# Layer 1 key norms by a quadratic form, and layer 2 self attention with spread keys and values

### Which function is being tuned?

```python
def _L1_xattn_ref(text, features, Wq_w, Wq_b, Wk_w, Wk_b, fn_w, qn_w, kn_w):
    features_n = rmsnorm(features, fn_w)           # 2048 x 512
    Q = jnp.einsum('btd,fd->btf', text, Wq_w) + Wq_b
    K = jnp.einsum('bsd,fd->bsf', features_n, Wk_w) + Wk_b
    Q = rmsnorm(Q, qn_w)
    K = rmsnorm(K, kn_w)
    scores = jnp.einsum('btf,bsf->bts', Q, K) * scale
    attn = jax.nn.softmax(scores, axis=-1)
    attended = jnp.einsum('bts,bsf->btf', attn, features_n)

def _L2_attn_ref(hidden_states, wq, wk, wv, wo):   # 32 heads of 16, 8 key heads
    q = (hidden_states @ wq.T).reshape(b, s, N_HEADS, HEAD_DIM).transpose(0, 2, 1, 3)
    k, v = ...                                     # 8 heads, each used by 4 query heads
    q = q * cos[None, None] + _rotate_half(q) * sin[None, None]
    k = k * cos[None, None] + _rotate_half(k) * sin[None, None]
    scores = jnp.einsum('bhqd,bhkd->bhqk', q, k) / math.sqrt(HEAD_DIM)
    final = jnp.where(allowed, scores, NEG)        # causal
    attn = jax.nn.softmax(final, axis=-1)
    out = jnp.einsum('bhqk,bhkd->bhqd', attn, v)
    return out @ wo.T
```

### What was edited?

In layer 1 cross attention the squared norm of a key row is computed from the context row f as f M f + f l + b b, where M is the product of the scaled key weights with themselves and l is twice the bias through those weights. M is symmetric, so only the blocks on and above the diagonal are computed, those above it doubled. Per tile TensorE multiplies the context by the triangle, and VectorE scales it, adds l and takes the row's product sum with the context row. The queries move ahead of the key tiles.

In layer 2 self attention the keys are turned once and spread into eight blocks of 128 columns, in each of which only one key head's 16 rows are not zero, so one product with a contraction of 128 gives four heads' scores. The values are spread likewise, and the products accumulate into a transposed output. The rows of the output weights are loaded in the matching order. Each step divides its probabilities by their sum before they are turned, and on VectorE this comes ahead of the next step's mask. The `ahead` unit numbered 20 moves in front of the scores, and the last step has none.

```diff
--- before.py
+++ after.py
...
-        self.rows = [stage[:, 2048 + 512 * j:2560 + 512 * j] for j in range(4)]
+        self.rows = [stage[:, 2048 + 512 * j:2560 + 512 * j] for j in range(2)]
+        self.line, self.waste = stage[:, 3072:3584], stage[:, 3584:4096]
+        self.form = self.wk
...
@@ -815,20 +817,34 @@
             for o in range(DC):
                 last = pe.transpose(k.ps(c)[:, o * P:(o + 1) * P], self.wk[:, o, c * P:(c + 1) * P], k.ident)
             last.then_inc(p.fill(f"wkn{c}"), 1)
+        for c in range(DC):
+            pe.wait_ge(*p.drained(f"wkn{c}"))
+        for i in range(DC):
+            pe.wait_ge(*p.room(f"form{i}"))
+            for c in range(DC):
+                last = pe.matmul(k.ps(i)[:, i * P:D], self.wkn[:, c, i * P:(i + 1) * P], self.wkn[:, c, i * P:D], start=c == 0, stop=c == DC - 1)
+            last.then_inc(p.fill(f"form{i}"), 1)
+        self.ln_pe(pe, p)
+        pe.wait_ge(*p.drained("bkT"))
+        pe.wait_ge(*p.room("line"))
+        for c in range(DC):
+            last = pe.matmul(k.ps(5), self.bkc[:, c:c + 1].broadcast_to([P, P]), self.wkn[:, c, :], start=c == 0, stop=c == DC - 1)
+        last.then_inc(p.fill("line"), 1)
+        pe.wait_ge(*p.drained("ln"))
+        pe.wait_ge(*p.room("q"))
+        self.project(pe, k.ps(6), self.wq, D).then_inc(p.fill("q"), 1)
         pe.wait_ge(*context_loaded(k))
+        for i in range(DC):
+            pe.wait_ge(*p.drained(f"form{i}"))
         for t in range(KT):
             pe.wait_ge(*p.room(f"k{t}"))
-            self.project(pe, k.ps(4 + t % 2), self.wk, D, src=k.ctxT[:, :, t * P:(t + 1) * P]).then_inc(p.fill(f"k{t}"), 1)
-            if t == 1:
-                self.ln_pe(pe, p)
-            if t == 3:
-                pe.wait_ge(*p.drained("ln"))
-                pe.wait_ge(*p.room("q"))
-                self.project(pe, k.ps(6), self.wq, D).then_inc(p.fill("q"), 1)
-            if t == 5:
+            for i in range(DC):
+                last = pe.matmul(k.ps(4 + t % 2)[:, i * P:D], k.ctxT[:, i, t * P:(t + 1) * P], self.form[:, i, i * P:D], start=i == 0, stop=i == DC - 1)
+            last.then_inc(p.fill(f"k{t}"), 1)
+            if t == 2:
                 pe.wait_ge(*p.drained("q"))
                 self.turn(pe, k.ps(6), self.q, DC).then_inc(p.fill("qT"), 1)
-            if t == 7:
+            if t == 5:
                 self.pe_second(pe)
         pe.wait_ge(*p.drained("q2T"))
...
@@ -891,11 +906,15 @@
         for c in range(DC):
             act.wait_ge(*p.filled(f"wkn{c}"))
             act.activation(self.wkn[:, c, :], k.ps(c), ACT.Copy).then_inc(p.drain(f"wkn{c}"), 1)
-        for t in range(KT):
-            if t == 2:
-                self.ln_act(act, p)
-            act.wait_ge(*p.drained(f"k{t}"))
-            act.activation(self.rows[t % 4], self.rows[t % 4], ACT.Square, accum_out=self.k_ssq[:, t:t + 1]).then_inc(p.mark(f"ksq{t}"), 1)
+        for i in range(DC):
+            act.wait_ge(*p.filled(f"form{i}"))
+            own, rest = slice(i * P, (i + 1) * P), slice((i + 1) * P, D)
+            if i < DC - 1:
+                act.activation(self.form[:, i, rest], k.ps(i)[:, rest], ACT.Copy, scale=2.0)
+            act.activation(self.form[:, i, own], k.ps(i)[:, own], ACT.Copy).then_inc(p.drain(f"form{i}"), 1)
+        self.ln_act(act, p)
+        act.wait_ge(*p.filled("line"))
+        act.activation(self.line, k.ps(5), ACT.Copy, scale=2.0).then_inc(p.drain("line"), 1)
...
         self.ln_dve(v, p)
+        k.link(v.tensor_tensor_reduce(out=self.waste, in0=self.bk, in1=self.bk, scale=1.0, scalar=0.0,
+                                      op0=ALU.mult, op1=ALU.add, accum_out=self.bk_ssq))
         v.wait_ge(*p.done("f_rs"))
+        self.dve_queries(v)
+        v.wait_ge(*p.drained("line"))
         for t in range(KT):
-            if t >= 4:
-                v.wait_ge(*p.done(f"ksq{t - 4}"))
             v.wait_ge(*p.filled(f"k{t}"))
-            v.scalar_tensor_tensor(out=self.rows[t % 4], in0=k.ps(4 + t % 2), scalar=self.rf[:, t:t + 1], in1=self.bk,
+            v.scalar_tensor_tensor(out=self.rows[t % 2], in0=k.ps(4 + t % 2), scalar=self.rf[:, t:t + 1], in1=self.line,
                                    op0=ALU.mult, op1=ALU.add).then_inc(p.drain(f"k{t}"), 1)
-            if t == 3:
-                self.dve_queries(v)
-            if t == 5:
+            v.wait_ge(*p.drained(f"k{t}"))
+            if t > 0:
+                v.wait_ge(*p.done(f"ksq{t - 1}"))
+            v.tensor_tensor_reduce(out=self.waste, in0=self.rows[t % 2], in1=k.ctxN[:, t, :], scale=1.0, scalar=0.0,
+                                   op0=ALU.mult, op1=ALU.add, accum_out=self.k_ssq[:, t:t + 1]).then_inc(p.mark(f"ksq{t}"), 1)
+            if t == 2:
                 v.wait_ge(*p.filled("qT"))
                 v.tensor_tensor(heads(self.qT, DC), heads(k.ps(6), DC), per_head(self.qk, P), ALU.mult).then_inc(p.drain("qT"), 1)
-            if t == 7:
+            if t == 5:
...
         v.wait_ge(*p.done(f"ksq{KT - 1}"))
+        k.link(v.tensor_tensor(self.k_ssq, self.k_ssq, self.rf, ALU.mult))
+        k.link(v.tensor_scalar(self.k_ssq, self.k_ssq, self.bk_ssq, 0.0, ALU.add, ALU.max))
         v.tensor_scalar(self.k_ssq, self.k_ssq, 1.0 / D, 1e-6, ALU.mult, ALU.add).then_inc(p.mark("k_var"), 1)
...
+        src, tab = k.dram["l2a"], slice(C_L2A["cos"].start, C_L2A["sin"].stop)
+        sp.dma_start(k.area("pack1", 0, C_L2A["wkv"].stop), src[:, 0:C_L2A["wkv"].stop]).then_inc(p.mark("load_pack"), 16)
+        sp.dma_start(self.tab, src[:, tab]).then_inc(p.mark("load_tab"), 16)
+        wo = src[:, C_L2A["wo"]].rearrange("p (o n) -> p o n", o=DC)
+        for g in range(GROUPS):
+            rows_ = wo[HALF * (g % 2):HALF * (g % 2 + 1), g // 2, :].rearrange("(j d) n -> d j n", d=HD2)
+            sp.dma_start(self.wo[HD2 * g:HD2 * (g + 1), :, :], rows_).then_inc(p.mark(f"load_wo{g}"), 16)
...
@@ -2534,61 +2568,49 @@
         self.ln_pe(pe, p)
         pe.wait_ge(*p.drained("ln"))
         pe.wait_ge(*p.loaded("load_pack"))
+        pe.wait_ge(*p.room("kv"))
+        self.project(pe, k.ps(1), self.wkv, 256).then_inc(p.fill("kv"), 1)
         pe.wait_ge(*p.room("q"))
         self.project(pe, k.ps(0), self.wq, D).then_inc(p.fill("q"), 1)
-        pe.wait_ge(*p.room("kv"))
-        self.project(pe, k.ps(1), self.wkv, 256).then_inc(p.fill("kv"), 1)
+        pe.wait_ge(*p.drained("kv"))
+        pe.wait_ge(*p.room("kT"))
+        self.turn(pe, k.ps(3), self.kn, 1).then_inc(p.fill("kT"), 1)
+        k.ahead3.pe(pe, 20)
         pe.wait_ge(*p.drained("q"))
-
-        def turn16(name, bank, src, first):
-            pe.wait_ge(*p.room(name))
+        pe.wait_ge(*p.room("qT"))
+        self.turn(pe, k.ps(4), self.by_head, PER_GROUP).then_inc(p.fill("qT"), 1)
+
+        def scores(i):
+            pe.wait_ge(*p.room(f"s{i}"))
+            pe.matmul(k.ps(i % 2), self.qT[:, (i // 2) * P:(i // 2 + 1) * P], self.spread_keys[:, (i % 2) * 512:(i % 2 + 1) * 512],
+                      start=True, stop=True).then_inc(p.fill(f"s{i}"), 1)
+
+        def attend(i):
+            pe.wait_ge(*p.drained(f"pT{i}"))
+            out = k.ps(6)[:, (i // 2) * P:(i // 2 + 1) * P]
             for j in range(4):
-                c = (first + j) * HD2
-                last = pe.transpose(k.ps(bank)[0:HD2, j * P:(j + 1) * P], src[:, c:c + HD2], k.ident)
-            last.then_inc(p.fill(name), 1)
-
-        for g in range(2):
-            turn16(f"qT{g}", 4, self.qn, 4 * g)
-        pe.wait_ge(*p.drained("kv"))
-        for j in range(2):
-            turn16(f"kT{j}", 3, self.kn, 4 * j)
+                g = 4 * (i % 2) + j
+                last = pe.matmul(out, self.spread_values[:, g * P:(g + 1) * P], self.pT[i % 2][:, j * P:(j + 1) * P], start=i == 0 and j == 0,
+                                 stop=i == self.STEPS - 1 and j == 3, skip_group_check=True)
+            return last
+
+        pe.wait_ge(*p.drained("kT"))
...
-        pe.wait_ge(*p.drained("kT1"))
...
-        def attend(g):
-            pe.wait_ge(*p.drained(f"pT{g}"))
-            for h in range(4):
-                c = 4 * g + h
-                last = pe.matmul(k.ps(6)[:, c * HD2:(c + 1) * HD2], self.pT[g % 2][:, h * P:(h + 1) * P], self.v[:, g * HD2:(g + 1) * HD2], start=True, stop=True)
-            if g == GROUPS - 1:
-                last.then_inc(p.fill("o"), 1)
-
+        pe.wait_ge(*p.room("oT"))
         scores(0)
-        for g in range(GROUPS + 1):
-            if g + 1 < GROUPS:
-                scores(g + 1)
-            if g + 2 < GROUPS:
-                turn16(f"qT{g + 2}", 4, self.qn, 4 * (g + 2))
-            if g < GROUPS:
-                k.ahead3.pe(pe, 20 + g)
-                pe.wait_ge(*p.done(f"exp{g}"))
-                pe.wait_ge(*p.room(f"pT{g}"))
-                self.turn(pe, k.ps(2 + g % 2), self.probs[g % 2], 4).then_inc(p.fill(f"pT{g}"), 1)
-            if g >= 1:
-                attend(g - 1)
-        pe.wait_ge(*p.drained("o"))
```

(141 more changed lines are left out.)

### What does the profiler show before the change?

How to read it: one execution, slowest core, us unless ns; L and a number is a source line. 1 busy time by engine, 2 the same in 40 slices (tenths; PEclk the granted TensorE clock), 3 DMA queues, 4 the chain that set the end, 5 groups by cost and what they waited for, 6 DMA issues and landing times.

```text
span 1746.2 us, 20740 instructions
## 1 busy us (share of the span) xinstructions
PE 1664.3 (95%) x7744; PEld 1059.8 (61%) x7744; DVE 1017.8 (58%) x1661; ACT 435.4 (25%) x876; POOL 60.1 (3%) x75
## 2 busy tenths in 40 slices
PE   8999889999999999999999999899999999999996
PEld 4455444457676643665566556565667778677774
DVE  2234322258888637778777877443276666766654
ACT  1311111134343320222022202231122333223320
POOL 0000000000000000000000000000101011000100
PEclk9999999999999999999999999999999999999998
DMA  9155540056676461221122213160311221212033
GB/s 352 62 182 174 192 188 1 12 206 244 249 298 248 174 196 43 79 69 64 59 80 67 66 54 121 46 247 21 95 52 48 78 67 41 78 48 91 29 165 140
DMA packets 69491, 206.34 MB, mean 118 GB/s; under 512 B 4408, under 2 KB 52536, under 8 KB 53568
## 3 DMA queue, kind: packets, MB, share of 16 engines
q1 hardware_dynamic: 33472, 187.78, 29.9%
q10 hardware_dynamic: 35968, 17.83, 3.5%
HBM read 189.54 MB, written 16.06 MB: 118 GB/s over the span
## 4 chain that ended last, share of the span: by engine, by line
PE 81%; DVE 10%; ACT 4%; issue 4%; ACTq 1%; POOL 0%; DMA 0%; DVEq 0%; POOLq 0%; SPq 0%
PE bank L246 12%; PE wide L2138 12%; PE wide L246 10%; PE wide L2251 10%; PE bank L297 7%; PE wide L297 4%; PE wide L1138 4%; PE bank L1190 3%; PE bank L1751 3%; DVE mem L2442 3%; PE wide L2145 3%; PE bank L239 3%; ACT mem L2363 2%; PE bank L598 2%; PE bank L1170 1%
## 5 line engine op out<-in xcount | busy, mean ns | idle before, releaser
L246 PE MATMUL bank<-mem 128*128 128x128 f32 (+3 forms) x1192 | 311.8, 415 | 7.2 <-ACT mem L234 5.6
L246 PEld LDWEIGHTS bank<-mem 128*128 128x128 f32 x1192 | 175.6, 194 | 122.5 <-issue 112.5
L2251 PE MATMUL wide<-mem 128*128 128x129 f32 x2048 | 242.9, 276 | 6.9 <-ACT mem L2363 6.9
L2138 PE MATMUL wide<-mem 128*128 128x512 f32 x512 | 243.3, 600 | 4.3 <-issue 2.4
L2251 PEld LDWEIGHTS wide<-mem 128*128 128x128 f32 x2048 | 235.0, 192 | 19.4 <-ACT mem L2363 9.7
L2416 DVE TENSOR_TENSOR mem<-wide,mem 128x512 f32<-128x512 f32 x256 | 176.4, 692 | 113.1 <-PE wide L2138 110.4
L246 PE MATMUL wide<-mem 128*128 128x128 f32 (+2 forms) x864 | 205.3, 389 | 1.8 <-ACT mem L234 1.1
L246 PEld LDWEIGHTS wide<-mem 128*128 128x128 f32 x864 | 127.6, 192 | 78.8 <-issue 74.0
L2442 DVE TENSOR_TENSOR mem<-mem 128x2048 f32<-128x2048 f32 (+1 forms) x80 | 144.0, 1861 | 41.2 <-ACT mem L2357 41.2
L2138 PEld LDWEIGHTS wide<-mem 128*128 128x128 f32 x512 | 89.0, 190 | 108.7 <-issue 70.8
L297 PE MATMUL bank<-mem 128*128 128x512 f32 (+1 forms) x344 | 148.6, 578 | 4.0 <-issue 4.0
(11 more groups left out here) (300 smaller groups left out, 1557.1 us busy)
## 6 DMA issues: line engine op xcount, KB each, us to landing
mem<-in_l1a SPq DMA_DIRECT2D x16, 2048.0 KB, 7.3
mem<-in_l1a SPq DMA_DIRECT2D x8, 2560.0 KB, 8.5
mem<-in_l2x SPq DMA_DIRECT2D x16, 1024.0 KB, 5.1
mem<-in_l3x SPq DMA_DIRECT2D x16, 1024.0 KB, 5.0
mem<-in_l0a SPq DMA_DIRECT2D x8, 1536.0 KB, 6.4
mem<-in_l0a SPq DMA_DIRECT2D x8, 1024.0 KB, 4.9
l2x_values<-mem ACTq DMA_DIRECT2D x32, 256.0 KB, 2.3
mem<-scan_cs SPq DMA_DIRECT2D x8, 1024.0 KB, 6.8
```

The source lines that it names most:

```text
L246: last = pe.matmul(out[:, 0:n], src[:, o, :], w[:, o, :], start=start and o == 0, stop=stop and o == DC - 1)
L2138: pe.matmul(self.k.ps(t % 2), self.keysT[:, t * P:(t + 1) * P], self.qT, start=True, stop=True).then_inc(ph.fill(f"s{t}"), 1)
L2251: last = pe.matmul(k.ps(2 + h // 2)[:, h % 2 * (P + 1):(h % 2 + 1) * (P + 1)], self.probsT[:, c:c + P], self.values[:, t, :], start=t == 0 ...
```

### How fast was the old version?

| | |
|---|---|
| time, median of 3 runs | 1746.66 us (1745.74 to 1751.22) |
| profiled execution | 1747.98 us, span 1746.2 us |
| TensorE busy (PE) | 1664.3 us, 95% of the span |
| VectorE busy (DVE) | 1017.8 us, 58% |
| ScalarE busy (ACT) | 435.4 us, 25% |
| chain that ended last | TensorE 81%, VectorE 10%, ScalarE 4%, issue 4% |
| mean granted TensorE clock | 0.986 of full speed |

### What was expected?

Both changed stages were taken as bound by TensorE. From 1746.7 us, 8.4 came off in layer 1 cross attention and 9 in layer 2 self attention, giving 1729 us, 1721 to 1738 in eight of ten cases.

### Did it help?

Run time went down by 1.1%.

The kernel after took 1729.51 us, median of 4 runs (1725.43 to 1731.48), beside 1748.33 us (1745.74 to 1751.22) for the kernel before: a ratio of 0.9889, 95% interval 0.9862 to 0.9916. The profiled execution took 1727.87 us.

What follows compares the result with a forecast made beforehand.

Steps and rivals of the forecast that it cites:

- A key tile from 3.43 to 2.16 us, sixteen times: Layer 1 cross attention: 1280 instead of 2048 TensorE columns a tile, about 2.16 us for 3.43, saves 20.3 us.
- 12.1 us to build the form and the line, 1.65 us of wait hidden, 1.4 given back: Layer 1 cross attention: form 8.7 us, line 3.4; 1.65 us input wait vanishes, new waits cost about 1.4; net 8.4 less.
- VectorE stays below TensorE in the key loop, at about 1.6 us a tile: Layer 1 key tiles: VectorE gets two passes a tile, about 1.6 us, still below TensorE's 2.16.
- A step of self attention from 5.44 to about 4.87 us, with VectorE's round at 4.5: Layer 2 self attention: TensorE about 4.87 us a step for 5.44, VectorE about 4.5; eight steps lose 4.6 us.
- 3 us for moving one unit (a tile of a later layer's values) ahead of the scores, where TensorE idled and the clock was low: Layer 2 self attention: a unit that took 5.08 us instead of 2.75 moves into TensorE's idle time, taken as 3 us.
- 1.5 us for a shorter tail, net of the wait in the last step: End of layer 2 self attention: 1.5 us gained, net of the last step's wait, which no unit fills now.
- The way to a slower kernel: Layer 2 self attention: TensorE waits every step, clock stays low, eight steps grow some 4 us each; about 1770 us; slower 0.05.

### Why was the prediction right?

The main cause of the 18.8 us (1748.33 to 1729.51, a ratio of 0.9889, 0.9862 to 0.9916) is that TensorE, which bounded both parts, has fewer columns to stream and fewer rows to issue. The layer 1 half alone took 9.6 us off, the layer 2 half alone 10.2. In layer 1 the columns are shown to be the cause. In layer 2 the trace puts about 7 of 11.0 us on rows, copies and waits and about 4 on a higher clock of TensorE; no run was made to part the two. The full steps are shorter at the same full clock, 4.77 us for 5.44, and with the dip of the clock at the end there in both traces the part was still 7.8 us shorter (61.3 for 69.1).

- **A key tile from 3.43 to 2.16 us, sixteen times.** Right: 2.16 in the trace after, and with all 2048 columns kept but everything else of the layer 1 half in place the kernel took 1765.67 us instead of 1740.24. The 25.4 us between them are sixteen tiles at 1.27 and the building at 5.1.
- **12.1 us to build the form and the line, 1.65 us of wait hidden, 1.4 given back.** Right: 8.7 and 3.4; the wait is gone; the new ones are 1.05 us for the weight copies and 0.4 at the end. I had 8.4 us for this half and the chip gave 9.6; between the traces it was 10.3. Some of that is clock: the turns of the key weights took 3.20 us before and 1.97 after, with the same code. With the layer 1 half alone they took 3.25, and the stretch was still 9.2 us shorter.
- **VectorE stays below TensorE in the key loop, at about 1.6 us a tile.** Right: its passes, 0.75, 0.69 and 0.08, leave it idle for 0.68 us in each 2.16.
- **A step of self attention from 5.44 to about 4.87 us, with VectorE's round at 4.5.** Right: 4.77 in a full step. The turn of the queries (0.44) is gone, and the scores take 0.86 us instead of 1.09. The division is done 1.2 us before TensorE wants it. The order on VectorE, which I had taken as given, is what keeps it so. With the next mask ahead of the division a step took 6.18 us, longer than before the change, and the kernel 1744.31 us against 1739.63.
- **3 us for moving one unit (a tile of a later layer's values) ahead of the scores, where TensorE idled and the clock was low.** Wrong, the one step that failed. With only layer 2 changed and the unit put back into the loop the kernel took 1739.02 us, and 1739.63 with the unit ahead; the part took 58.7 us in the trace with the unit back, 58.1 in the kernel after. The unit fills a wait of 2.1 us where it went and leaves one of 2.0 us in the last step. The slow first unit (5.08 us for 2.75) did get fast, but in both places, so the clock had not fallen for want of that unit: 2.3 of the 3 us came, for a reason that stays open.
- **1.5 us for a shorter tail, net of the wait in the last step.** The size was right, in part by luck. From the last turn to the addition the part took 10.6 us before and 6.9 after, 3.7 less; the new wait of 2.0 leaves 1.7. But 1.7 of the 3.7 is the clock in the product of the output weights (5.40 to 3.70 us), which the forecast did not count on. The other 2.0, for a division, a turn and a copy that are gone, only pay for the wait.

Taken together layer 2 self attention lost 11.0 us between the traces where 9 were forecast: 1.1 up to the first mask, 6.3 in the loop with its last wait, 3.7 behind it. About 4.0 of them (2.3 in the first unit, 1.7 in the output product) are TensorE's clock, which stayed at its full level of 2.4 GHz where it had fallen to half. The forecast time, 1729 us against 1729.51, came closer than the forecast gain: the sum started from 1746.7 us, the kernel before took 1748.33 beside the kernel after, and the gain was 18.8 us where 17.4 were forecast.

The two dips of the clock before the change are not alike. The one in the first step goes with the old code: in all three traces that have the old self attention (the kernel before, layer 1 alone changed, and layer 1 changed with the whole matrix) the first unit took 5.08 to 5.22 us, and in none of the four with the new one. The one at the end does not: the old code had it in all three, with 5.40 us for the output product, but the new code had it too in one trace of four. With only layer 2 changed the clock stood at half its full level for some six microseconds behind the last turn, and the output product took 5.48 us. So 1.7 us of the gain between the traces are not sure to come in every execution.

The way to a slower kernel, a clock that stays low through the loop, did not come about: in the kernel after it was 1.00 throughout the part, and the fall at the end with only layer 2 changed cost some 3 us.

What of the new code keeps the clock up in the first step stays open. The unit's place is ruled out. What TensorE did just before it fell was to turn slices of 16 columns and to do products over 16 rows, with waits of 0.6 to 0.7 us between them; the new code has no such turns and products, and no run put them back alone. The fall at the end of the new code came right behind the wait of 1.98 us in the last step, but behind the same wait in the kernel after the clock stayed at 1.00.

### What carries over to other kernels?

Where one engine bounds a stage without gaps, as TensorE did in the key tiles here, a change is worth the rows that it takes from that engine, and the sum can be done from start-to-start times in the trace. If only a norm of a product is wanted, a symmetric form in four blocks a side costs 62.5% of the columns (1280 of 2048 a tile), and pays when its building (12.1 us here) is spread over enough tiles (20.3 us saved on sixteen). When a loop runs over three engines, follow one round of waits, not the busy times: the same instructions on VectorE in another order made a step of 4.77 us into one of 6.18.

### What did the runs show of the hardware?

Spreading the heads cost no TensorE time. In the kernel before eight rows of scores with a contraction of 16 took 1.09 us, and eight rows of output with only 16 columns 0.89 us, from start to start; after, the scores of a step take two rows of 512 columns, 0.86 us, and the eight rows of output, now with 128 columns each, 0.90. A likely reason, which no run tested alone, is that each row has a weight load ahead of it, and that this load takes no less time for 16 rows of weights than for 128. The loads in the lines view of the kernel before (busy us, mean ns of one):

```profile
L2564 PEld LDWEIGHTS wide<-mem 16*128 16x128 f32 x64 | 8.1, 196 | 1.3 <-issue 1.1
...
L2571 PEld LDWEIGHTS bank<-mem 128*128 128x128 f32 x64 | 7.8, 192 | 0.5 <-ACT mem L2617 0.5
```

A load of 16 rows and 128 columns took 196 ns, one of 128 rows and 128 columns 192. The Trainium skill, "TensorE: Matmul & The Clock Gate", section "LDWEIGHTS (loading the stationary operand)", says the same: the time goes by the columns of the weights and not by their rows. The trace agrees on the rows; loads of 128 rows and 16 columns took 92 ns (line L2547), less, though not by as much as the columns.

The busy share of TensorE alone did not tell when the granted clock fell. In the 12 us from the start of layer 2 self attention and in the next 10 it was busy for 9.51 and 8.56 us before the change, and the clock of the second stretch was 0.70. With only layer 2 changed and the unit put back into the loop it was busy for less in both, and the clock stayed at 1.00:

```profile
1135.00:1147.00 12.00, 8.69 (x29) 4.66 (x27) 6.99 (x26) 1.09 (x2) 0.55 (x1) 1.00 0.82 317
1147.00:1157.00 10.00, 8.10 (x27) 4.45 (x28) 6.96 (x11) 2.60 (x5) 0.00 (x0) 1.00 1.01 425
```
